# Placing k and eight q heads straight into their rows, the other heads by a row scratch, without clock products at the seam

### Which function is being tuned?

```python
h = ssm_kernel(...)                                  # 192 tokens x 512
h = concatenate([h, txt], axis=1)                    # 320 tokens x 512
h = h + attn(layernorm(h), Wq, Wk, Wv, Wo)
h = h + ffn(layernorm(h), w1, b1, w2, b2)

def attn(x, Wq, Wk, Wv, Wo):                         # H = 32 q heads, HKV = 8, dk = 16
    q = rope((x @ Wq).reshape(B, S, H, dk).transpose(0, 2, 1, 3))
    k = rope((x @ Wk).reshape(B, S, HKV, dk).transpose(0, 2, 1, 3))
    v = (x @ Wv).reshape(B, S, HKV, dk).transpose(0, 2, 1, 3)
    scores = einsum('bhgqd,bhkd->bhgqk', q.reshape(B, HKV, 4, S, dk), k) / sqrt(dk)
    attn = softmax(scores + causal_mask, axis=-1)
    return einsum('bhgqk,bhkd->bhgqd', attn, v)... @ Wo
```

### What does the change do?

The columns of Wq and Wk, and the rotation's table, are ordered so that a pair row is (pair, head) instead of (head, pair). With that, k (unit 0) and q heads 0 to 7 (the lower half of unit 1) go from `rope_parts` straight into their rows of `heads_k` and `heads_q`: twelve transfers of 64 rows in all, eight issued by the sync engine and four by ScalarE. The other 24 q heads go through a scratch in DRAM laid out as (eight heads, row, head, token), by six stores of 64 rows each; their loads stand at the start of the attention's sync program. TensorE waits for heads 8 to 15 before the maxima of group 2, and for the last sixteen before those of group 4. The three clock products at the start of the attention are gone. ScalarE's sign chunks in the projection are 3, 1, 1 instead of 2, 1, 2.

```diff
--- before.py
+++ after.py
@@ -79,7 +79,7 @@
     pair = np.arange(PAIRS, dtype=np.float32)
     theta = np.float32(1.0) / np.power(np.float32(10000.0), np.float32(2.0) * pair / np.float32(DK)).astype(np.float32)
     ang = (np.arange(SEQ, dtype=np.float32)[:, None] * theta[None, :]).astype(np.float32)
-    cos, sin = (np.tile(f(ang).astype(np.float32).T, (P // PAIRS, 1)) for f in (np.cos, np.sin))
+    cos, sin = (np.tile(np.repeat(f(ang).astype(np.float32).T, KV, axis=0), (2, 1)) for f in (np.cos, np.sin))
     rope = np.stack([cos, sin, sin, cos], axis=1)
     ident = np.eye(P, dtype=np.float32)
     i = np.arange(P)
@@ -117,7 +117,7 @@
     parts = lambda a: [modes(a[..., 0]), modes(a[..., 1])]
     shared = [log_dt, modes(L0_tok_inv_A_real), modes(L0_tok_A_imag)] + parts(arr(L0_tok_B_ri))
 
-    split = lambda w: np.ascontiguousarray(arr(w).reshape(KC, P, -1, PAIRS, 2).transpose(1, 0, 4, 2, 3).reshape(P, KC, 2, -1))
+    split = lambda w: np.ascontiguousarray(arr(w).reshape(KC, P, -1, KV, PAIRS, 2).transpose(1, 0, 5, 2, 4, 3).reshape(P, KC, 2, -1))
     blocks = lambda w, n: np.ascontiguousarray(arr(w).reshape(n, P, -1).transpose(1, 0, 2))
 
     by_groups = lambda w: arr(w).reshape(KC, 2, GQ, DK, D).transpose(0, 2, 1, 3, 4).reshape(D, D)
@@ -554,16 +554,17 @@
 
     ROWS = 3 * DK
 
-    def __init__(self, nc, sb, sem, k_rows, q_rows, padding):
+    def __init__(self, nc, sb, sem, q_rows, padding):
         self.nc, self.padding = nc, padding
         self.q = sb("heads_q", [P, HEADS, SEQ], BF16)
         self.k = sb("heads_k", [P, KV, SEQ], BF16)
         self.s_fill = sem("s_heads_filled")
         self.s_in = [sem(f"s_heads_in{u}") for u in range(3)]
-        self.s_stored = [sem(f"s_parts_stored{u}") for u in range(3)]
-
-        self.rows = (KV * PAIRS, P, P)
-        self.scratch = [k_rows, q_rows[0:HEADS // 2], q_rows[HEADS // 2:HEADS]]
+
+        self.s_first = sem("s_first_heads_in")
+        self.s_stored = {u: sem(f"s_parts_stored{u}") for u in (1, 2)}
+        self.scratch = [q_rows[n] for n in range(3)]
+        self.FIRST = 6 * 16
 
     def fill(self, engine):
 
@@ -582,19 +583,29 @@
 
         self.parts = sb("rope_parts", [P, 3, 2, 2, SEQ], BF16)
 
+    def place(self, engine, u, part, at):
+
+        to, done = (self.q, self.s_first) if u else (self.k, self.s_in[0])
+        for e in range(2):
+            row = at + e * PAIRS
+            engine.dma_start(to[row:row + PAIRS, 0:KV, :], self.parts[0:KV * PAIRS, u, part, e, :]).then_inc(done, 16)
+
     def store_part(self, engine, u, part):
 
-        rows = self.scratch[u][:, part * DK:(part + 1) * DK, :].rearrange("h (c e) t -> h c (e t)", e=2)
-        engine.dma_start(rows, self.parts[0:self.rows[u], u, part].rearrange("p e t -> p (e t)")).then_inc(self.s_stored[u], 16)
+        half = P // 2
+        for n in ((0,), (1, 2))[u - 1]:
+            src = self.parts[half * (u == 1 or n == 2):half * (u == 1 or n == 2) + half, u, part]
+            rows = self.scratch[n][part * DK:(part + 1) * DK].rearrange("(e c) h t -> (c h) e t", e=2)
+            engine.dma_start(rows, src).then_inc(self.s_stored[u], 16)
 
     def load(self, engine, u):
 
-        engine.wait_ge(self.s_stored[u], 32)
-        dst = self.k if u == 0 else self.q[:, (u - 1) * 16:u * 16]
-        rows = self.scratch[u].rearrange("h c t -> c h t")
-        both, high = (dst[DK:3 * DK], dst[0:DK]) if u == 0 else (dst[0:2 * DK], dst[2 * DK:3 * DK])
-        engine.dma_start(both, rows).then_inc(self.s_in[u], 16)
-        engine.dma_start(high, rows[0:DK]).then_inc(self.s_in[u], 16)
+        eights = ((0,), (1, 2))[u - 1]
+        engine.wait_ge(self.s_stored[u], 32 * len(eights))
+        for n in eights:
+            dst = self.q[:, (n + 1) * KV:(n + 2) * KV]
+            engine.dma_start(dst[0:2 * DK], self.scratch[n]).then_inc(self.s_in[u], 16)
+            engine.dma_start(dst[2 * DK:3 * DK], self.scratch[n][0:DK]).then_inc(self.s_in[u], 16)
 
 
 def project(nc, env, heads, X, signs):
@@ -619,6 +630,7 @@
         UNITS = ((KV * PAIRS, "wk", 0), (P, "wq", 0), (P, "wq", P))
 
         psT = [psE[k // 2][:, k % 2, 0:SEQ] for k in range(KC)]
+        HIGH_LOW = (((0, DK), (2 * DK,)), ((0, 2 * DK), (DK,)))
         CLOCK = 8
         block = ctx.enter_context(nc.Block())
 
@@ -631,10 +643,14 @@
             for u in range(len(UNITS)):
                 for part in range(2):
                     sp.wait_ge(s_lo if part else s_hi, 2 * u + 2)
-                    heads.store_part(sp, u, part)
+                    if u < 2:
+                        heads.place(sp, u, part, HIGH_LOW[u][part][0])
                 if u == 1:
-                    heads.load(sp, 0)
-                    heads.load(sp, 1)
+                    for part in range(2):
+                        heads.store_part(sp, u, part)
+                if u == 2:
+                    for part in range(2):
+                        heads.store_part(sp, u, part)
 
 
         @block.vector
@@ -702,6 +718,10 @@
                 for eo in range(2):
                     act.wait_ge(s_rot, 2 * u + eo + 1)
                     nc.scalar.copy(parts[0:rows, u, 0, eo], rot[0:rows, u % 2, eo]).then_inc(s_hi, 1)
+                if u < 2:
+                    act.wait_ge(s_hi, 2 * u + 2)
+                    act.wait_ge(heads.s_fill, 48)
+                    heads.place(act, u, 0, HIGH_LOW[u][0][1])
 
             nc.scalar.activation(warm[:, :], ident[:, 0:1], ACT.Exp)
             act.wait_ge(s_v, 1)
@@ -804,7 +824,6 @@
                 if g % 2:
                     tiles.append(("last", g // 2))
 
-        CLOCK = 3
         EVEN_WEIGHTED, ODD_WEIGHTED, ODD_PART, JOIN, IN_PLACE, INVERT, NORMALISE, PROJECT = 4, 0, 1, (1, 0), (1, 1), ((1, 2), (1, 3)), (1, 4), (0, 1, 2)
 
         TAIL = ["weighted", (1, 0), "in place", (1, 1), (2, 0), (3, 0)]
@@ -815,6 +834,7 @@
 
         @block.sync
         def _(sp):
+            heads.load(sp, 1)
             heads.load(sp, 2)
             for g in range(KV):
 
@@ -926,16 +946,17 @@
                 pe.wait_ge(s_odd, 2 * m + 2)
                 nc.tensor.matmul(psW[1][:, 0:SEQ], heads.swap[:, :], den[:, :], start=True, stop=True).then_inc(s_swap, 1)
 
-            for _ in range(CLOCK):
-                nc.tensor.matmul(psM[0][:, :], consts[:, 0:P], consts[:, 0:512], start=True, stop=True)
-            pe.wait_ge(heads.s_in[0], 32)
-            pe.wait_ge(heads.s_in[1], 32)
+            pe.wait_ge(heads.s_in[0], heads.FIRST)
+            pe.wait_ge(heads.s_first, heads.FIRST)
 
             for g in range(-AHEAD, KV):
                 m = g + AHEAD
+                if m == KV // 4:
+
+                    pe.wait_ge(heads.s_in[1], 32)
                 if m == KV // 2:
 
-                    pe.wait_ge(heads.s_in[2], 32)
+                    pe.wait_ge(heads.s_in[2], 64)
                 for unit in range(UNITS):
                     if m < KV:
                         maxima(m, unit)
@@ -1129,7 +1150,7 @@
     RING = 8
     CHUNKS = 2 * D * INNER // (P * CHUNK)
 
-    DURING_PROJECTION, BEFORE_LAYERS = (2, 1, 2), 14
+    DURING_PROJECTION, BEFORE_LAYERS = (3, 1, 1), 14
 
     def __init__(self, nc, sb, sem, w1, w2):
         self.nc = nc
@@ -1645,7 +1666,7 @@
                 sp.dma_start(dst if len(w.shape) != len(dst.shape) else dst[tuple(slice(None) for _ in w.shape)], w).then_inc(env["s_attn_w"], 16)
 
         env["loads_early"], env["loads_late"] = loads_early, loads_late
-        heads = Heads(nc, sb, sem, nc.dram_tensor("k_rows", (KV, 2 * DK, SEQ), BF16).ap(), nc.dram_tensor("q_rows", (HEADS, 2 * DK, SEQ), BF16).ap(), padding)
+        heads = Heads(nc, sb, sem, nc.dram_tensor("q_rows", (HEADS // KV - 1, 2 * DK, KV, SEQ), BF16).ap(), padding)
         state_space(nc, env, ssm, X, heads)
         signs = Signs(nc, sb, sem, w1, w2)
         env["b1"], env["b2"], env["b1_halves"] = sb("b1_rows", [P, INNER]), sb("b2_rows", [P, D]), sb("b1_halves", [P, INNER // 2])
```

### What did one profiled run look like?

The page is one execution under the profiler, slowest core; times in us unless marked ns, Lnnn a source line. Parts: engine busy times, 40 slices in busy tenths (PEclk is TensorE's granted clock), DMA queues, the critical chain, the costliest instruction groups (busy, mean ns, idle before and its releaser), DMA issues. The chain is left out here.

```text
span 179.1 us, 3345 instructions; the slowest of 8 cores (177.3 to 179.1 us)
## 1 busy us (share of the span) xinstructions
PE 130.4 (73%) x1186; PEld 76.8 (43%) x1186; DVE 123.4 (69%) x301; ACT 118.2 (66%) x263; POOL 45.5 (25%) x141
## 2 busy tenths in 40 slices
PE   0000000596756999798899998989998999999992
PEld 0000000596744467644555554444343354445661
DVE  1999999999175186619995597672528859988411
ACT  3999996744333767799074798666972847995330
POOL 1000000000004000001264153252300657987800
PEclk9999999999999698888888888888888888888886
DMA  5999992000009995884033343229800000000102
GB/s 94 245 318 300 281 220 64 0 4 4 4 4 242 289 325 177 186 221 74 2 124 118 117 124 118 47 81 281 236 9 0 0 0 2 0 4 0 59 0 88
DMA packets 7743, 19.97 MB, mean 112 GB/s; under 512 B 880, under 2 KB 3888, under 8 KB 7248
## 3 DMA queue, kind: packets, MB, share of 16 engines
q1 hardware_dynamic: 6576, 15.58, 31.9%
q10 hardware_dynamic: 1152, 4.19, 7.9%
HBM read 18.25 MB, written 1.47 MB: 110 GB/s over the span
## 5 line engine op out<-in xcount | busy, mean ns | idle before, releaser
L531 PE MATMUL psK<-ssm_apart,ssm_v 128*32 128x32 f32 x384 | 11.9, 276 | 35.5 <-ACT ssm_apart L285 35.5
L1036 DVE TENSOR_REDUCE mx<-psP 128x2 f32<-128x512 f32 (+2 forms) x40 | 22.9, 604 | 12.2 <-PE psP L858 7.0
L531 PEld LDWEIGHTS psK<-ssm_apart,ssm_v 128*32 128x32 f32 x384 | 11.7, 194 | 35.7 <-issue 35.7
L1003 ACT ACTIVATE prob<-psS 128x512 f32<-128x512 f32 x32 | 18.7, 604 | 11.7 <-PE psS L885 11.4
L1154 ACT ACTIVATE w_signs<-w_stage 128x1024 bf16<-128x1024 f32 x16 | 16.9, 1055 | 3.9 <-PEq L762 3.2
L1113 POOL TENSOR_SCALAR_AFFINE_SELECT prob<-prob 128x256 f32<-128x256 f32 x32 | 12.9, 407 | 19.8 <-ACT prob L1003 19.2
L1160 ACT ACTIVATE w_stage<-w_stage 128x1024 f32<-128x1024 f32 x16 | 16.9, 1059 | 0.3
L755 PE MATMUL psP<-sb_wo,att 128*128 128x512 f32 (+1 forms) x32 | 14.1, 712 | 0.0
L674 POOL MEMSET ln_power<- 128x3 f32 x1 | 0.1, 100 | 51.0 <-POOLq L146 51.0
L285 ACT ACTIVATE ssm_apart<-ssm_w,consts 128x576 f32<-128x576 f32 (+2 forms) x10 | 7.8, 848 | 7.3 <-DVE ssm_w L491 7.3
L909 PE MATMUL psW<-prob,heads_v 128*32 128x192 f32 (+1 forms) x128 | 10.1, 441 | 0.8 <-POOL prob L1113 0.8
(11 more groups left out here) (213 smaller groups left out, 331.0 us busy)
## 6 DMA issues: line engine op xcount, KB each, us to landing
w_stage<-in_w SPq DMA_DIRECT2D x8, 512.0 KB, 9.8
w_stage<-in_w ACTq DMA_DIRECT2D x8, 512.0 KB, 3.6
heads_q<-in_padding SPq DMA_DIRECT2D x1, 1920.0 KB, 21.6
sb_wq<-in_wq SPq DMA_DIRECT2D x1, 1024.0 KB, 9.6
sb_wo<-in_wo SPq DMA_DIRECT2D x1, 1024.0 KB, 13.7
b_rows<-in_b SPq DMA_DIRECT2D x1, 1024.0 KB, 7.8
rope<-in_rope SPq DMA_DIRECT2D x1, 640.0 KB, 7.0
q_rows<-rope_parts SPq DMA_DIRECT2D x4, 160.0 KB, 3.2
```

The costliest lines, as they stand in the source:

```text
L531: mm = nc.tensor.matmul(psK[bank][j * STEP:(j + 1) * STEP, row - first], V[:, part, :, h], apart[:, part, :, :, h], start=(part == 0), sto ...
L1003: nc.scalar.activation(prob[:, (g // 2) % 2, i % (2 * GQ), :], o[:, :], ACT.Exp, scale=DK ** -0.5).then_inc(s_exp, 1)
L1036: done(nc.vector.tensor_reduce(to, of, AX.X, ALU.max, negate=True), n)
```

### How fast was the old version?

| what | value |
|---|---|
| time before | 180.79 us, median of 3 runs (180.59 to 181.04) |
| the profiled execution's own time | 180.77 us |
| span of its slowest core | 179.1 us (all cores 177.3 to 179.1) |
| mean granted TensorE clock, that core | 0.871 |
| TensorE matmul busy | 130.4 us (73%) |
| VectorE busy | 123.4 us (69%) |
| ScalarE busy | 118.2 us (66%) |
| GpSimd busy | 45.5 us (25%) |

### What was predicted before the run?

One chain was to bind the seam: last q heads' rotation, SyncE's issues, block change, first score product. Maxima start at 77.6 instead of 79.3, a 1.7 us gain, less 0.1 for contention: 179.2 us, range 177.6 to 180.9.

### Faster or slower?

Run time went up by 0.94%.

| | before | after |
|---|---|---|
| time, median | 180.72 us (11 runs, 179.66 to 181.04) | 182.22 us (11 runs, 181.38 to 182.99) |
| ratio | | 1.0094, 95% interval 1.0063 to 1.0126 |
| on a second chip, median | 180.46 us (13 runs) | 181.81 us (10 runs) |
| span of the profiled core | 179.1 us | 179.7 us |
| matmul busy | 130.4 us | 128.0 us |

The changed kernel is slower by 1.5 us, where 1.5 us of gain was forecast. On the second chip the same kernels stand 1.35 us apart, with a ratio of 1.0054; its interval, 0.9984 to 1.0124, includes no difference.

The account below looks back on a forecast made before the run.

Parts of the forecast that it names:

- The last low part is made when it was before: End of the projection: the rotation's last low part still made by 74.85 us, so SyncE starts its four stores at 74.9.
- The sync engine issues four stores in 2.4 us, and the block changes 0.3 us behind it: Seam: stores at 0.59 us each keep SyncE busy from 74.9 to 77.3; block changes and maxima start at 77.6.
- The lower clock may come back: Seam, 2.5 us without a product: clock 0.50 would make score products take 1.6 times as long for some 3 us.
- the case against it: Behind the seam: clock at 0.50 with late heads 8 to 15 on top, ending at 181.5 us; slower overall given 0.09.
- The products go, so TensorE starts 3.2 us sooner: Attention start: removing TensorE's six clock products saves 3.2 us; k and eight q heads, in place by about 75, bind nothing.
- Heads 8 to 15 land near 82 and are wanted at 84: Attention start: heads 8 to 15, loaded at 77.6 to 79 us, land near 82, ahead of their use at 84.

### Why was the prediction wrong?

The change was forecast at 179.2 us, a gain of 1.5, and took 182.22, a loss of 1.5 (ratio 1.0094, interval 1.0063 to 1.0126). The main cause of the loss is that the sync engine issues the four stores of the last sixteen q heads behind the last low part and ahead of the change of block. With these four stores moved behind that change, and the load of their heads with them, the same kernel took 178.2 us, 2.1 us under the kernel before on the same chip, where the unmoved kernel is 1.35 to 1.5 us above it on two other chips: 3.5 to 3.6 us come back.

The forecast had priced these four stores. Below, a distance is counted from the end of TensorE's last value product, on the slowest core of the profiled executions before and after the change, unless other cores are named. The first score maxima came at 4.24 us before the change; the forecast put them at 2.6 and they came at 4.52.

**"The last low part is made when it was before": the step that failed.** The forecast began the four stores at the old end of the rotation, 0.2 us ahead of the value product, and put ScalarE's new work at nothing without a reason. The last low part came at 1.08 us, 1.2 us later than the sum had it. ScalarE makes the high part that it is taken from. Before the change it waited 3.6 us for the rotation's sums; in the changed kernel it waits for none, as it issues four of the placements, 3.28 us in all, between its sign chunks. It began the last high part at 73.81 us of the trace, 1.0 us after the first of its sums was ready. That these issues are what makes ScalarE late is read from this row; no run took them away from ScalarE. A run that only grouped the sign chunks as before, with one more ahead of the last high part, shows the path from ScalarE to the block: the last low part came at 3.4 to 3.7 us on cores at a mean granted clock of 0.97 or 0.98, where cores at that clock had it at 1.2 to 2.4 in the changed kernel, and the time was 182.3 and 182.7 us.

**"The sync engine issues four stores in 2.4 us, and the block changes 0.3 us behind it": nearly right, then mis-sized.** The sync engine was free when the last low part came, as forecast: it had waited 0.64 us for it. The four stores took 2.60 us from there, 0.2 more than forecast. Halving a store didn't halve its issue: one began every 0.62 to 0.65 us, as the two twice as large had before the change. But the first maxima came 0.84 us behind the last issue, where 0.3 was taken from a block that ended with ScalarE's copies. The three terms, 1.22, 0.20 and 0.54 us, are the 2.0 us by which the maxima missed their place. The Trainium skill, "DMA: Bandwidth & Descriptors", section "Issuing engines are not separate DMA queues", says that starting transfers from several engines saves only the sequencer's time to start them, which is usually small beside the transfer. Here four issues took 2.53 us, a store landed 2.2 us behind its issue, and the issues stood on the path.

**"The lower clock may come back": it came, on all eight cores.** TensorE idled 4.5 us, the granted clock fell from 0.81 to 0.50, until 84 us on the slowest core, and maxima to first score product took 10.69 us instead of 9.71. With three products put into the idle stretch, ahead of the change of block, one core kept 0.81 and took 9.69 us. The forecast had this as the case against it, at 181.5 us together with late heads, but left it out of its sum. This 1.0 us and the 2.0 us above make the 3.0 us between forecast and time. It is the smaller part, and it isn't measured alone: with those three products the kernel still took 181.95 us, but one core lost its clock again and another waited for heads.

**"The products go, so TensorE starts 3.2 us sooner": right for direct placement, too simple for the kernel before.** With the four stores out of the way, putting the products back cost 3.5 us (two chips, each run taken against the kernel before), so there they are on the path. No core of the changed kernel waits for its first heads, whose transfers were issued by 73.3 us of the trace on the slowest core, where about 72 was forecast; all wait for the block. In the kernel before, the products covered most of a wait: its first q heads landed 1.5 us ahead of the first maxima on the slowest core. Taking the products out of it alone made it 1.3 us slower, 181.57 against 180.3: the maxima then waited for these heads and began 4.36 and 3.56 us behind the value product on the two cores that stood at 0.81 before, against 4.24, and ran at a granted clock of 0.50.

**"Heads 8 to 15 land near 82 and are wanted at 84": 3.7 us too early on the slowest core.** They landed at 85.7, and TensorE waited 0.34 us. Where the clock was kept, one core waited 1.75 us for them, since its maxima reached them sooner. Their load is issued at the change of block, ahead of four more transfers for the last sixteen heads and beside a load of 512 KB for the weights. Where the four other transfers were moved back together with their stores, it landed 2.8 to 4.0 us behind its last issue instead of 5.1 to 7.5.

**What stays open.** Against the kernel before, the slowest core lost 0.28 us in front of the maxima and 0.98 behind them, 1.26 us together, where the medians are 1.5 us apart on one chip and 1.35 on the other. The rest isn't assigned; the slowest of eight cores varies by a microsecond or two from one execution to the next. How the 0.98 us divides between the clock and the late heads wasn't measured. Nor was the cost of the four issues taken alone: moving the stores also shortens the idle stretch, keeps the clock at 0.81 on three of four cores, and brings heads 8 to 15 sooner. The loss sits on the even-numbered cores, where the last low part comes 1.0 us or more behind the value product (median span 179.2 us, 177.7 before, on the second chip); on the odd-numbered ones, with 0.2 to 0.4, the kernel takes about its old time (178.0, 177.9 before).

### What carries over to other kernels?

Ahead of a point where all engines meet, add up what one queue has to issue behind its last input, at the distance from issue to issue that the trace shows, whatever the size. Then ask when that last input will be there: an engine that gets transfers to issue has less time for its own work, and a pause of it that looked free may be used up. Stores that nobody needs soon belong behind such a point. Before filler work is taken out, find what would be waited for in its place, and keep in mind that an idle stretch in front of dense products can be paid for a second time, by the clock.

### What did the runs show of the hardware?

- On the sync engine the issue of one transfer of 40 to 80 KB took 0.57 to 0.66 us in most cases, up to 1.2 in the changed kernel, and the next began 0.04 us later when it waited for nothing. Two stores of 160 KB before were issued 0.65 us apart. Halving the bytes of a store from 160 to 80 KB took its landing from 3.2 to 2.2 us but not its issue down.
- The same load of heads 8 to 15 from DRAM, 240 KB in two transfers, landed 5.1 to 7.5 us behind its last issue in the changed kernel, where four more load transfers followed at once on the same queue, and 2.8 to 4.0 us behind it where these came 6 to 7 us later.
- The first maxima came 0.7 to 0.84 us behind the sync engine's last issue where that ended the block (cores at 0.81 of the changed kernel), and TensorE began 0.3 us behind ScalarE's last copy where that ended it (kernel before).
- Three clock products took 3.41 us at a granted clock of 0.81. Behind 1.94 us without a product they took 4.72 us on one core, whose clock was 0.81 at 75 to 76 us, when they began, and 0.50 from 77 us. On another core the clock stayed at 0.81 behind 1.95 us without a product. So an idle stretch of that length can go either way.
- In the profiled execution of the changed kernel cores 2 and 3 stood at 1.00 of the clock from 84 us, cores 0 and 1 of the same die at 0.81; their spans were 170.8 and 172.0 us against 178.9 and 176.8.
